# Storing the result of a four-layer kernel in sixteen transfers instead of one

## The diff under test

SyncE gets a second program in the last layer. It waits for each of the sixteen additions in turn and stores the two tiles that the addition has completed. The store at the end is gone; SyncE still waits for `phase_end`, and then for all sixteen transfers. `read(i, "o", n)` names the semaphore and the count that the addition of pair `n` in pass `i` reaches.

```diff
@@ attention()
             dve_prog.append(dve_)
             pool_prog.append(pool_)
+            def sp_out(sp):
+                for i in range(PASSES):
+                    for n in range(2):
+                        tt = slice(4 * i + 2 * n, 4 * i + 2 * n + 2)
+                        sp.wait_ge(*read(i, "o", n))
+                        sp.dma_start(out_v[:, tt, :], x_sb[:, tt, :]).then_inc(stored, 16)
+
             sp_prog.append(sp_)
+            if last_layer:
+                sp_prog.append(sp_out)
@@ sp_store()
             sp.wait_ge(phase_end, 4 * (len(pe_prog)))
-            sp.dma_start(out_v, x_sb[:, 0:TILES, :]).then_inc(stored, 16)
-            sp.wait_ge(stored, 16)
+            sp.wait_ge(stored, 16 * 2 * PASSES)
```

## What the kernel has to compute

```python
xn = _layernorm(x, axis=-1)
# L3_attn: 16 heads of 64, causal softmax, output projection and bias
# L3_ffn: xn @ quantized kernel + bias + low-rank part
x = x + _L3_attn_ref(xn, L3_attn_Wq, L3_attn_Wk, L3_attn_Wv, L3_attn_Wo, L3_attn_bo) \
      + _L3_ffn_ref(xn, L3_ffn_kernel, L3_ffn_bias, L3_ffn_a, L3_ffn_b)
return x            # (16, 256, 128) float32, 2 MB
```

## Baseline

| | |
|---|---|
| time, median of 3 runs | 2131.37 us (2127.63 to 2134.86) |
| time of the profiled execution | 2135.2 us |
| its span | 2133.4 us |
| mean granted TensorE clock | 0.964 of full speed |
| busy: PE / DVE / ACT / POOL | 1965.4 / 1499.4 / 1156.8 / 897.9 us |
| DMA traffic | 37.19 MB, 17 GB/s in the mean |

### One profiled run, no edit

How to read it: one execution, slowest core, us unless ns; L and a number is a source line. 1 busy time by engine, 2 the same in 40 slices (tenths; PEclk the granted TensorE clock), 3 DMA queues, 4 the chain that set the end, 5 groups by cost and what they waited for, 6 DMA issues and landing times.

```text
span 2133.4 us, 47543 instructions
## 1 busy us (share of the span) xinstructions
PE 1965.4 (92%) x15804; PEld 1512.2 (71%) x15804; DVE 1499.4 (70%) x5508; ACT 1156.8 (54%) x3575; POOL 897.9 (42%) x1416
## 2 busy tenths in 40 slices
PE   5787887399999999999999899999989999999998
PEld 2555654278888888888888566666667777777776
DVE  6999963287676777676776656566657777777776
ACT  3444352155565555565555455555546666666665
POOL 3112265545555555555555311111125555555554
PEclk9898799699999999999999999999999999999999
DMA  6000016700000000000000000000000000000001
GB/s 187 23 2 1 2 38 154 177 27 2 2 2 2 2 2 2 2 2 2 2 2 2 1 1 1 1 1 1 1 1 2 2 2 2 2 2 1 2 2 41
DMA packets 40592, 37.19 MB, mean 17 GB/s; under 512 B 5664, under 2 KB 38560, under 8 KB 39456
## 3 DMA queue, kind: packets, MB, share of 16 engines
q1 hardware_dynamic: 34720, 29.82, 4.4%
q0 software_dynamic: 5632, 4.33, 1.4%
HBM read 23.53 MB, written 10.62 MB: 16 GB/s over the span
## 4 chain that ended last, share of the span: by engine, by line
PE 69%; DVE 12%; issue 10%; ACT 4%; POOL 3%; DMA 1%; another core or an unknown queue 0%; POOLq 0%; DVEq 0%; SPq 0%; ACTq 0%
PE bank L1321 9%; PE bank L1308 7%; PE bank L1247 5%; PE bank L1343 5%; PE bank L1294 5%; PE bank L1291 5%; PE bank L1232 3%; PE bank L1234 3%; PE bank L1233 3%; PE bank L1311 2%; PE bank L1240 2%; PE bank L1768 2%; PE bank L1333 1%; PE bank L1332 1%; PE bank L1697 1%
## 5 line engine op out<-in xcount | busy, mean ns | idle before, releaser
L1579 POOL TENSOR_TENSOR work<-work 128x128 f32<-128x128 f32 (+1 forms) x1048 | 508.1, 516 | 622.6 <-DVE work L1507 622.6
L1374 ACT ACTIVATE work<-work 128x128 f32<-128x128 f32 x524 | 206.8, 395 | 453.2 <-DVE work L1493 453.2
L1502 DVE COPY work<-bank 128x384 f32<-128x384 f32 x520 | 281.8, 547 | 21.2 <-PE bank L1321 6.4
L1375 ACT ACTIVATE work<-work 128x256 f32<-128x256 f32 x524 | 258.7, 494 | 0.0
L1321 PE MATMUL bank<-w_const,work 128*128 128x128 f32 x1560 | 223.7, 279 | 1.2 <-POOL work L1579 1.2
L1493 DVE CUSTOM_DVE_ANT_0 work<-bank,mask 128x256 f32<-128x256 f32 x524 | 219.9, 420 | 0.0
L1321 PEld LDWEIGHTS bank<-w_const,work 128*128 128x128 f32 x1560 | 170.8, 140 | 43.6 <-issue 30.2
L1492 DVE CUSTOM_DVE_ANT_0 work<-bank,mask 128x128 f32<-128x128 f32 x524 | 151.1, 288 | 56.9 <-PE bank L1294 50.5
L1308 PE MATMUL bank<-work 128*64 128x256 f32 x1032 | 168.4, 404 | 4.4 <-DVE work L1475 4.4
L1232 PE MATMUL bank<-l_xn_hi,l_qk_hi 128*128 128x256 f32 x532 | 164.3, 309 | 5.8 <-DVE work L1475 4.5
L1393 ACT ACTIVATE work<-bank 128x512 f32<-128x512 f32 x266 | 155.3, 584 | 18.4 <-PE bank L1234 13.1
(11 more groups left out here) (337 smaller groups left out, 4883.4 us busy)
## 6 DMA issues: line engine op xcount, KB each, us to landing
w_l<-in_l SPq DMA_DIRECT2D x1, 3210.5 KB, 12.9
w_l<-in_l SPq DMA_DIRECT2D x2, 1540.0 KB
w_f<-in_f SPq DMA_DIRECT2D x1, 3072.0 KB, 14.3
x_sb<-in_x SPq DMA_DIRECT2D x4, 512.0 KB, 5.8
normed_rows<-work SPq DMA_DIRECT2D x1, 2048.0 KB, 9.3
even_experts<-x_sb SPq DMA_DIRECT2D x8, 256.0 KB, 3.6
residual<-x_sb SPq DMA_DIRECT2D x1, 2048.0 KB, 9.8
qk<-in_qk SPq DMA_DIRECT2D x2, 1024.0 KB
```

Of the source, the lines that this page charges most:

```text
L1375: act.activation(pr[g % 4][:, Q1], pr[g % 4][:, Q1], ACT.Exp, scale=-1.0, bias=nmx[:, g % 4, 1:2], accum_out=sm[:, g % 4, 1:2]).then_inc(s ...
L1502: dve.tensor_copy(pt[g % 4], PS[2 + g % 2][:, 0:384]).then_inc(s_te.s, 1)
L1579: ins = pool.tensor_tensor(w, w, spread(rc[:, g % 4, q:q + 1], w.shape[1]), ALU.mult)
```

## On the chip

New time over old: 0.9969, so close to no change.

| | before | with the change |
|---|---|---|
| time, median of 20 runs each | 2131.25 us (2126.70 to 2138.63) | 2125.55 us (2119.14 to 2132.26) |
| ratio, with its 95% interval | | 0.9969 (0.9961 to 0.9978) |
| time / span of the profiled execution | 2135.2 / 2133.4 us | 2132.26 / 2130.5 us |
| last addition starts, in the profiled execution | 2123.83 us | 2127.74 us |
| the tail: issue of the last store to the end of the span | 9.1 us | 2.3 us |

The kernel is 0.31% faster, 5.7 us by the medians, and by the interval between 4.7 and 8.3 us. The profiled execution of the changed kernel is a slow one of its kind (the longest of the 20), so the two spans are not to be subtracted from each other; the trace is read stretch by stretch instead.

A forecast was written before the change was run, and what follows sets the result against it. The prediction took TensorE to bound the kernel where the change acts, followed by a tail without computation. Landing of the last store, 8.7 - 2.4 = 6.3 us less, took 2131.37 us to 2125.1, range 2121 to 2129.5.

The forecast's parts named there:

- TensorE bounds the stretch: In the 64 us before the last result, TensorE is busy for 63.37 us, the DMA engines for 1%.
- the sum: At the kernel's end, landing of the last store falls from 8.7 to 2.4 us: 6.3 us less.
- The last store can't be issued earlier: At the kernel's end, the store's issue already follows the end of the last addition by 0.07 us.
- Landing of the last store: At the kernel's end, the lone 128 KB store takes an estimated 2.4 us where 2,048 KB took 8.7.
- the slope between two rows: From 256 KB in 3.6 us and 2,048 KB in 8.7, 128 KB would take 3.2 us.
- the stated bounds of 5.2 and 7: Bounds in us on the 6.3 us saved at the kernel's end.
- The other fifteen stores: Under the last layer's matmuls, they add no more than about a microsecond in all.
- The rival: Each early store holds up TensorE or its instruction fetches 0.8 us; about 2138 us; slower by over 0.3% had chance 0.03.
- the chances: For the whole kernel: 0.49 faster by over 0.3%, 0.48 within 0.3%, 0.03 slower by over 0.3%.

## Afterwards

### Why the prediction was right, and where a term was off

**The main cause.** The change is 5.7 us faster by the medians (2131.25 to 2125.55 us; ratio 0.9969, 0.9961 to 0.9978), because 128 KB instead of 2,048 KB have to be stored after the last addition: from the issue of the last store to the end of the span, the tail, it is 2.3 us where it was 9.1. When only the last pair was stored with a small transfer and the other thirty tiles went out in one large one after the addition before it (32.6 us earlier), the kernel took 2123.3 us, ratio 0.9963; so it is the size of the last transfer that counts, not the number of the earlier ones. When the same sixteen transfers were all issued after the last addition, it took 2131.5 us, ratio 1.0004, with a tail of 10.3 us; so the cut by itself gains nothing: it pays only because it lets all but the last piece leave under the matmuls.

**TensorE bounds the stretch, and the DMA engines idle beside it.** Right in what the sum needs of it. Between the first and the last of the sixteen additions of the last layer it is 489.94 us before and 489.86 with the change, with TensorE busy for 479.5 of 483 us and the DMA engines for 1% and 2% of the time. That TensorE alone sets the pace is not shown: shortly before the last addition the chain of work that ends last leaves TensorE for 4.0 us (2113.39 to 2117.39 before) and goes through ScalarE and VectorE.

**The last store can't be issued earlier, and nothing else has to change.** Right. It followed the end of the addition by 0.07 us before and by 0.03 with the change. So the drain of all engines at the end of the layer, which the old store waited for, had cost no more than these 0.07 us.

**Landing of the last store: forecast 2.4 us, with 3.2 by the slope between two rows (256 KB in 3.6 us, 2,048 KB in 8.7).** This term of the sum was too large: it took 1.8 us. The slope was drawn from a median of 3.6 us for 256 KB, and that median stands for eight stores issued in a row. The forecast said that it holds queueing and took 0.8 us off for it; the trace of before shows more. The eight stores by their line there:

```profile
L298 SPq DMA_DIRECT2D even_experts<-x_sb x8: 360/796/880, 49.2 to 54.2; - x8
...
DMA to landing us min/median/max: 2.3/3.6/3.7
```

The first of them, with none ahead of it, landed in 2.3 us, and from the fourth on they took 3.5 to 3.7. So 1.3 us of the 3.6 came from the row. The slope from 2.3 us to the 8.7 us of the 2,048 KB gives 1.8 us for 128 KB (2.3 - 6.4 x 128 / 1,792), an estimate from the trace of before alone and what was measured. The 1,920 KB store, which took 8.2 us, lies on the same line, which is about 1.3 us and 0.0036 us per KB. The tail therefore shrank by 6.8 us (9.1 - 2.3) where 6.3 were forecast, inside the stated bounds of 5.2 and 7.

The Trainium skill, "DMA: Bandwidth & Descriptors", section "Anatomy of one DMA — SWDGE (gpsimd) path", fits a transfer issued by GpSimd as 2.0 us fixed plus its bytes at 436 GB/s. These stores are issued by SyncE, on another path, and by that fit would take 2.3 us for 128 KB and 6.8 us for 2,048 KB (estimates from that page); the traces show 1.8 and 8.7, so by the line of 1.3 us and 0.0036 us per KB the fixed part is smaller here and the rate lower, and the measurement decides.

**The other fifteen stores cost at most about a microsecond in all.** Right, and the bound was generous: the stretch between the additions was 489.96 us with no early store, 489.86 with fifteen and 489.95 with sixty, so a cost of more than about 0.1 us in all does not fit these traces. The rival, 0.8 us of TensorE or of instruction fetch per early store, falls with the same three numbers. (Its total of 12.8 us was a slip: that is sixteen times 0.8, and there are fifteen early stores, 12.0 us.) That the medians differ by 5.7 us and not by 6.8 needs no cost: 6.8 us are a ratio of 0.9968, well inside the interval, and the kernels that end in the same small store gave 0.9976 (no early store), 0.9963 (one large early store) and 0.9962 (sixty early stores) beside 0.9969.

**The time, 2125.1 us, and the chances.** The time came out at 2125.55. That it is so close is partly luck: the tail lost 0.5 us more than forecast, and the medians differ by 1.1 us less than the tail, and both are small beside the 12 to 13 us by which single executions of one kernel spread. That faster and no change were about even was fair: the gain of the tail, 0.32% of the time, stands right at the bound of 0.3%, and the measured 0.31% does too. The spread was taken from three times and not explained in the prediction. It goes with the granted clock: over the 20 runs of the changed kernel the span went from 2117.4 us at a mean clock of 0.969 to 2130.5 at 0.956. The clock does not make the gain: these 20 runs had a mean clock of 0.962 and a mean span of 2124.1 us, and 31 runs of the kernel before had a mean clock of 0.962 too and a mean span of 2129.5, 5.4 us more. In the two profiled executions the span is only 2.9 us shorter though the tail is 6.8 us shorter, because the last addition came 3.9 us later, and the first of the sixteen already 4.0 us later. Of these 4.0 us, 2.3 arose between the last addition of the second layer and the first of the third, where the same 275 matmuls took TensorE 53.65 us at a clock of 0.89 instead of 50.38 at 0.94. Why the clock differed there is open.

### What to carry to other kernels

A store at the end is in full on the path, whatever bounds the rest; keep behind the last computation only the piece that this computation produces, and let the rest leave earlier, in as many or as few transfers as is convenient. Size the gain as the old time from issue to landing less that of a lone transfer of the remaining size. Where the trace has only transfers issued in a row, take the first of the row and not their median (2.3 against 3.6 us here). The Trainium skill, "DMA: Bandwidth & Descriptors", section "Bandwidth", advises to batch transfers to 1 MiB or more; the sixteen stores in a row at the end agree with it (10.3 us against 9.1 for one), while fifteen of them under matmuls cost nothing that could be seen.

Where a difference of a few microseconds is to be explained between two long traces, compare a stretch between the same two instructions (489.9 us six times in six profiles, within 0.1), not the spans, which differed for reasons that lay hundreds of microseconds ahead of the change.

### What the runs showed of the hardware

- Stores of 512-byte rows from SBUF to HBM ran at 290 GB/s beside TensorE, VectorE, ScalarE and GpSimd at work, and slowed none of them visibly: 82 matmuls in 9.00 us with a DMA share of 0.77 and with none.
- Of eight stores of 256 KB issued in a row the first lands 2.3 us after its issue, the last three 3.6 to 3.7 us after theirs.
- SyncE issues stores of 128 KB back to back every 0.53 us, each landing 1.9 to 2.0 us after its issue instead of 1.8; at that pace sixteen pieces take 10.3 us where one transfer takes 9.1.
- Each transfer adds sixteen packets of its own: the page counts 40,592 packets before, 40,608 with one transfer more and 40,832 with fifteen more, 240 in all, every one of them in the class under 512 B (5,664 and 5,904).
